# A graph network's layer-0 tile loop: layer-1 products between aggregation groups, transposes ahead of the dense product

## What was changed

- In the step of tile k the first six chunks of tile k-1's layer-1 products stand behind the neighbour groups 3, 4 and 5, two to each (`EARLY = 6`); VectorE adds them before it turns to tile k's neighbour sum.
- The transposes for tile k+1 (`begin`) stand ahead of tile k's dense product, with four chunks behind that. In the last two tiles they stay at the end of the step, and two chunks remain behind the dense product.
- ScalarE's fourth copy of transposed counts stands between the two roots and `g1`, and its copy of `ab` behind the bf16 copy of the counts.
- In the last tile VectorE's fillers between the links of the normalisation are fewer.

```diff
@@ VectorE
                 if prev and cur:
                     eng.wait_ge(sem("wt"), prev[0] + 3)
                     itself(row(wt, prev[0]))
+                    for n in range(EARLY):
+                        lift(n)
...
                 if prev:
-                    for n in range(5 if last else 13):
+                    for n in range(EARLY if cur else 0, EARLY + 2 if last else 13):
                         lift(n)
...
-                    fill(5, 6)
+                    fill(8, 9)
...
-                    fill(7, 8)
+                    fill(10)
...
-                    fill(9, 10, 11, 12)
+                    fill(11, 12)
@@ ScalarE
                 if prev:
+                    roots(prev[0])
+                take(k, 3)
+                if prev:
                     normal(prev[0], g1)
-                take(k, 3)
                 take(k, 4)
...
-                eng.wait_ge(sem("abt"), k + 1)
-                eng.activation(abT[:, :, :].rearrange("p c n -> p (c n)"), pab, ACT.Copy).then_inc(sem("abfree"), 1)
...
                 eng.dma_start(counts_b[bass.ds(k, 1), :, :, :].rearrange("a p j d -> (a p) j d"), cb).then_inc(sem("cb_out"), 16)
+                eng.wait_ge(sem("abt"), k + 1)
+                eng.activation(abT[:, :, :].rearrange("p c n -> p (c n)"), pab, ACT.Copy).then_inc(sem("abfree"), 1)
                 if last:
+                    roots(k)
                     normal(k, hk)
@@ TensorE
             def step(cur, prev, last=False):
+                ending = cur and isinstance(cur[0], int) and cur[0] >= NT - 2
...
                         if g + 3 < 7:
                             turn(k, s, g + 3)
+                        if prev and g in (3, 4, 5):
+                            if g == 3:
+                                eng.wait_ge(sem("g1"), prev[0] + 1)
+                                eng.wait_ge(sem("diag"), prev[0] + 1)
+                            gathered(range(2 * g - 6, 2 * g - 4))
                     mul.then_inc(sem("q"), 1)
...
+                def begin():
+                    eng.wait_ge(sem(f"tk{1 - s}0"), 16 * (r + s) + 16)
+                    for g in range(3):
+                        turn(k + 1, 1 - s, g)
...
                 if prev:
-                    gathered(range(0, 3))
+                    gathered(range(EARLY, EARLY + 3))
                 turn_ab()
-                if prev:
-                    gathered(range(3, 5))
+                if not ending:
+                    begin()
+                elif prev:
+                    gathered(range(EARLY + 3, EARLY + 5))
                 dense()
                 if prev:
-                    gathered(range(5, 13))
-                if not last:
-                    eng.wait_ge(sem(f"tk{1 - s}0"), 16 * (r + s) + 16)
-                    for g in range(3):
-                        turn(k + 1, 1 - s, g)
+                    gathered(range(EARLY + 5 if ending else EARLY + 3, 13))
+                if ending and not last:
+                    begin()
```

More of the change, by code:

```diff
@@ L38 @@
 FIRST_CODE, LATER_CODE = 28, 112
+EARLY = 6
 assert NG * G == EC and P % GS == 0 and SH % SB == 0
@@ L732, in take, with roots @@
                    .then_inc(sem("tv"), 1)
-            def normal(k, to):
+            def roots(k):
                 eng.wait_ge(sem("ss"), k + 1)
@@ L738, in normal @@
                 eng.activation(ln1[:, 0:1], mv1[:, 1:2], ACT.Sqrt, bias=eps[:, :]).then_inc(sem("sd1"), 1)
+            def normal(k, to):
                 eng.wait_ge(sem("ln1"), k + 1)
@@ L860, in step, with gathered @@
             def step(cur, prev, last=False):
+                ending = cur and isinstance(cur[0], int) and cur[0] >= NT - 2
+                def gathered(chunks):
+                    j, z = prev
+                    of, g = (wt, g1) if cur else (tk[:, 0, :, :, 1], hk)
+                    for n in chunks:
+                        eng.wait_ge(sem("af"), 13 * j + max(n + 1, 3))
+                        if n < 12:
+                            mul = mm(pL[:, n % 3, :], g[:, n % 2 * P:n % 2 * P + P], of[:, 4 * (n // 2):4 * (n // 2) + 4, :], True, True)
+                        else:
+                            for o in range(2):
+                                mul = mm(pL[:, 0, o * P:o * P + P], g[:, o * P:o * P + P], of[:, NT - 1, :], True, True)
+                        mul.then_inc(sem("ag"), 1)
                 if cur:
@@ L873, in step @@
                             turn(k, s, g + 3)
-                    mul.then_inc(sem("q"), 1)
[L876 to L886, removed]
+                        if prev and g in (3, 4, 5):
[3 more added lines that the diff above has]
+                            gathered(range(2 * g - 6, 2 * g - 4))
+                    mul.then_inc(sem("q"), 1)
+                def begin():
+                    eng.wait_ge(sem(f"tk{1 - s}0"), 16 * (r + s) + 16)
+                    for g in range(3):
+                        turn(k + 1, 1 - s, g)
                 def turn_ab():
@@ L898, in dense @@
                     mul.then_inc(sem("e"), 1)
-                if prev:
+                if not cur:
                     eng.wait_ge(sem("g1"), prev[0] + 1)
                     eng.wait_ge(sem("diag"), prev[0] + 1)
-                if not cur:
                     gathered(range(13))
```

## The computation

```python
h = relu(layernorm(x))                       # layer 0
t1 = h @ W1
msg = (t1[src] + feat[src] * feat[dst] @ W2) / scale[:, None]
agg = segment_sum(msg, dst)
embed = where(in_cnt > 0, t1 + agg, 0) + b
embed = leaky_relu(embed); embed = embed / max(norm(embed), 1e-12)
x = x + embed
h = relu(layernorm(x))                       # layer 1
h7 = segment_sum((h @ W)[col_sl] * norm[:, None], row_sl) + b
x = x + relu(h7 @ W1 + b1) @ W2 + b2
```

## Where the time went without the edit

| | before |
|---|---|
| time, median of 3 runs | 2206.51 us (2205.33 to 2207.3) |
| profiled execution | 2204.85 us, span 2201.1 us |
| PE busy | 1858.0 us (84%) |
| DVE busy | 1347.5 us (61%) |
| POOL busy | 1084.2 us (49%) |
| ACT busy | 484.8 us (22%) |
| scatters, L377 POOL | 806, mean 1007 ns |

### Profiler output for the unedited kernel

The page is one execution under the profiler, slowest core; times in us unless marked ns, Lnnn a source line. Parts: engine busy times, 40 slices in busy tenths (PEclk is TensorE's granted clock), DMA queues, the critical chain, the costliest instruction groups (busy, mean ns, idle before and its releaser), DMA issues. The chain is left out here.

```text
span 2201.1 us, 23161 instructions
## 1 busy us (share of the span) xinstructions
PE 1858.0 (84%) x7229; PEld 1148.7 (52%) x7239; DVE 1347.5 (61%) x2028; ACT 484.8 (22%) x639; POOL 1084.2 (49%) x1561
## 2 busy tenths in 40 slices
PE   5599768779999999646655599999989999999996
PEld 1178622246777776534433375778863444434443
DVE  7977779854454544223322245656578787878877
ACT  1000110025555555323222252400160000000000
POOL 1888888888788888888888800000004000000000
PEclk9755579899999999878877799999989999999999
DMA  7788850016766666324333362197516555656544
GB/s 283 321 336 328 330 201 9 9 58 232 249 239 239 239 239 239 139 101 164 135 120 129 127 223 84 46 310 219 169 46 170 153 158 166 191 163 177 164 139 131
DMA packets 339274, 394.93 MB, mean 179 GB/s; under 512 B 114448, under 2 KB 320634, under 8 KB 326267
## 3 DMA queue, kind: packets, MB, share of 16 engines
q1 hardware_dynamic: 220297, 306.93, 39.9%
q10 hardware_dynamic: 93110, 86.22, 11.9%
q0 software_dynamic: 25792, 0.88, 1.0%
HBM read 221.43 MB, written 172.51 MB: 179 GB/s over the span
## 5 line engine op out<-in xcount | busy, mean ns | idle before, releaser
L377 POOL DMA_INDIRECT table<-valT,idxT x806 | 811.6, 1007 | 163.6 <-issue 161.4
L2010 PE MATMUL psum<-wgt,big 128*65 128x384 f32 (+4 forms) x1600 | 530.3, 492 | 5.6 <-DVE wgt L1958 5.5
L1958 DVE SCALAR_TENSOR_TENSOR wgt<-ratio,l3q,fcj 128x768 f32<-128x768 f32 (+4 forms) x450 | 418.2, 955 | 92.9 <-PE psum L2010 80.8
L2010 PEld LDWEIGHTS psum<-wgt,big 128*65 128x65 f32 x1600 | 218.8, 138 | 307.9 <-issue 278.5
L789 PE MATMUL psum<-hx,region 128*128 128x257 f32 x1250 | 301.5, 389 | 10.0 <-DVEq L577 5.0
L789 PE MATMUL psum<-region,g 128*128 128x512 f32 (+1 forms) x672 | 270.1, 547 | 1.0 <-DVE big L592 1.0
L592 DVE TENSOR_TENSOR big<-big,psum 128x512 f32<-128x512 f32 (+1 forms) x325 | 209.6, 664 | 86.9 <-PE psum L789 86.4
L375 POOL MEMSET rest<- 128x256 f32 x722 | 237.0, 328 | 48.5 <-issue 48.0
L789 PEld LDWEIGHTS psum<-hx,region 128*128 128x128 f32 x1250 | 235.3, 197 | 42.0 <-ACT region L731 5.7
L857 PE MATMUL psum<-ident,tk 128*128 128x128 f32 x625 | 105.7, 306 | 166.4 <-DMA tk<-table 165.8
L857 PEld LDWEIGHTS psum<-ident,tk 128*128 128x128 f32 x625 | 98.7, 207 | 173.3 <-DMA tk<-table 167.9
(11 more groups left out here) (218 smaller groups left out, 1597.7 us busy)
## 6 DMA issues: line engine op xcount, KB each, us to landing
table<-tk SPq DMA_DIRECT2D x25, 3200.0 KB
fcj<-counts SPq DMA_DIRECT2D x125, 384.0 KB, 3.5
tk<-table SPq DMA_DIRECT2D x25, 1664.0 KB, 13.8
counts<-region ACTq DMA_DIRECT2D x25, 1600.0 KB
tk<-table SPq DMA_DIRECT2D x25, 1536.0 KB, 10.2
fcj<-counts SPq DMA_DIRECT2D x50, 448.0 KB, 3.8
counts_t<-region ACTq DMA_DIRECT2D x25, 800.0 KB
counts_b<-region ACTq DMA_DIRECT2D x25, 800.0 KB
```

Of the source, the lines that this page charges most:

```text
L377: eng.indirect_dma_start(out=table, out_offset=bass.IndirectOffsetOnAxis(idxT[:, c:c + 1], 0), in_=valT[:, c, :], in_offset=None).then_inc ...
L1958: eng.scalar_tensor_tensor(out=wgt[:, n % NW, u, 0:w], in0=rb[:, 2 * i + u, t0 * P:t0 * P + w], scalar=qs[:, k, 2 * i + u:2 * i + u + 1], ...
L2010: last = eng.matmul(acc[p % 2][u][0:FW, b, 0:hi - lo], ftx[:, k, 2 * i + u, :], wgt[:, n % NW, u, lo:hi], start=k == 0, stop=k == NT - 1, ...
```

## Forecast, written ahead of the run

GpSimd's scatters bound the loop until the last table lands at 1268.70, then TensorE's work and its chains of waits. 5.7 + 2.0 + 3.7 - 1.4 = +10 us gave 2216.5 us, range 2210 to 2222.

## On the chip

Change in run time: +0.40%.

| | before | after |
|---|---|---|
| time, median | 2205.98 us (2202.53 to 2208.91, 17 runs) | 2213.83 us (2209.31 to 2233.56, 16 runs) |
| ratio of the means, 95% interval | | 1.0040 [1.0026, 1.0054], +8.8 us (the medians differ by 7.9) |
| profiled execution | 2204.85 us, span 2201.1 | 2216.23 us, span 2212.4 |

Slower by 0.4%. A few single runs of this kernel and of its variants lie about 20 us above their median; they stay in the ratios and widen the intervals.

The account below looks back on a forecast made before the run.

Parts of the forecast that it names:

- the loop's earlier part: Tile loop before the last wait for a table, ending at 1268.70: what is saved there only makes that wait longer.
- the dense product and four chunks: Last scatter-bound tile: 1.7 us of dense product and about 3.5 us of products, partly at low clock, behind the landing: +5.7 us.
- TensorE would wait for the diagonal: Last scatter-bound tile and the next: VectorE's diagonal comes later than TensorE wants it, new waits of 1.5 and 0.5 us.
- the last tile would lose 3.7 us: Last tile: dense product six products later, then normalisation of about 7.3 us with two products left beside it: +3.7 us.
- small gaps that close: A credit for a few small gaps that close in return, perhaps -1.4 us.
- an earlier one, by 11 us: Not-slower case: earlier loads and stores disturb scatters less, last table lands 11 us sooner: 2205.5 us; chances same 0.08, faster 0.03.

## Looking back

### Why the prediction was right

It said: slower, +10 us in the sum, 2216.5 us, range 2210 to 2222. The median is 2213.83 us, the ratio 1.0040 [1.0026, 1.0054], +8.8 us. The main cause of the outcome is the tail of the tile loop, behind the landing of the last table that GpSimd's scatters hold up (the end of TensorE's last wait for a table): from there to the final products, the 13 chunks of the last tile's own layer-1 aggregation, TensorE needs 70.7 us instead of 57.9. What the change does to TensorE in the steps before is swallowed by the next wait for a table. Of the 12.8 us of added path the last tile's part is shown by timed runs: with its step alone in the old order the kernel took 2207.74 us, 5.7 less. The early transposes' part is shown in the traces, but in the time nothing is seen of it, as an earlier landing pays it back. That the sum came close to the measured time is in part luck: it missed costs of some 5 us and a credit of 3.4 us, which nearly cancel.

- **It said that the loop's earlier part does not count, since TensorE waits for the table anyway.** Right for TensorE: two new waits of 47 and 40 us over the loop, for the diagonal of the weights (which the layer-1 products read) and for ScalarE's copy of `ab` (the input of the dense product), and the low clock behind them only shortened the wait for the table from 166 to 56 us. With the transposes back at the end of every step the wait for the diagonal fell to 13 us and the time stayed at 2213.69 us. Wrong in one respect: the landing came earlier, see below.
- **It said that the dense product and four chunks come to stand behind the last landing, +5.7 us.** The traces show +5.1 us. With the transposes put back in that one step the path was 6.2 us shorter than in a control with the same steps written out, and the medians were 2204.05 and 2212.61 us; the intervals of the two ratios overlap ([0.9988, 1.0041] and [1.0022, 1.005]).
- **It said that TensorE would wait for the diagonal, 1.5 and 0.5 us in the last two tiles.** 1.84 and 0.50 us. (The trace calls these two idle times "issue"; the diagonal was done at 1283.45 and 1313.15 us, 0.1 us ahead of the products that use it.)
- **It said that the last tile would lose 3.7 us, since the normalisation is left with two chunks beside it.** Right up to the final products: 5.9 - 1.8 = +4.1 us, and 0.5 of them are the wait for the diagonal just named. What it had no term for comes behind: TensorE, idle for 2.1 and 3.3 us in that stretch, does the first of the final products at the low clock, and they take 13.10 us and not 11.49, +1.6 us. With this step alone in the old order the kernel took 2207.74 us, ratio 1.0014 [1.0005, 1.0022] instead of 1.0040 [1.0026, 1.0054]: 5.7 us less. This is the part of the slowdown that timed runs show most surely.
- **It booked -1.4 us for small gaps that close.** At most 0.2 us of that are seen. From the first neighbour product of the last scatter-bound tile to that of the last tile the stretch grew by 3.5 us, and two waits in it make 3.75: 1.84 us for the diagonal, and 1.91 us for the copy of `ab`, which the prediction did not have. ScalarE's copy of `ab` now stands behind the issue of the store of the bf16 counts, and that issue held ScalarE's queue for 7.4 us. With the transposes and the last tile both in the old order this wait stayed, 2.5 us in the last two tiles, and the kernel took 2208.27 us, ratio 1.0013 (2.9 us more than before).
- **It had no term for the landing, and named an earlier one, by 11 us, as the way in which the kernel would not be slower.** That way exists, but is worth less than 11 us: the last table lands 3.4 us earlier in the profile of the changed kernel. Over one trace each of eight kernels, from GpSimd's first pause in the loop to the landing passed 696.9 to 700.4 us with the transposes at the end and 690.2 to 692.8 with them early. In time the transposes' place alone makes no difference (1.0045 with them back at the end, 1.0040 as changed; 1.0013 and 1.0014 when the last tile's step is the old one). The missing credit (3.4 us), the missing costs (1.6 us of low clock, 1.9 us for the copy of `ab`) and the 1.4 us of gaps that did not close nearly cancelled, and so the sum was close by luck.

ScalarE's queue after, where the store's issue (7.37 us) holds up the copy of `ab`:

```profile
1291.42 7.37 ACTq L782 DMA_DIRECT2D counts_b<-region  x1
1298.84 0.60 ACT L784 ACTIVATE abT<-psum 128x512 f32<-128x512 f32 x1 [7.52 <-issue]
```

Before, the copy came first and the store's issue, 4.77 us, held up nothing:

```profile
1287.66 0.60 ACT L771 ACTIVATE abT<-psum 128x512 f32<-128x512 f32 x1 [2.56 <-PE psum L891]
...
1291.12 4.77 ACTq L777 DMA_DIRECT2D counts_b<-region  x1
```

TensorE after: busy time and granted clock around the final products, which start at 1335.97. Level 0.50 is 1.2 GHz, 1.00 is 2.4 GHz.

```profile
1328.00:1331.00 3.00, 1.01 (x5) 1.00 0.00 0
1331.00:1334.00 3.00, 1.57 (x6) 1.00 0.00 0
1334.00:1337.00 3.00, 1.03 (x3) 1.00 0.02 5
1337.00:1340.00 3.00, 3.00 (x5) 0.50 0.00 0
1340.00:1343.00 3.00, 3.00 (x7) 0.93 0.00 0
```

TensorE had worked for 3.6 us of the nine from 1328 to 1337 when its granted clock fell to 0.50. In the kernel before it was busy for 4.75 of the six from 1320 to 1326, ahead of the same products, and stayed at 1.00. The Trainium skill, "TensorE: Matmul & The Clock Gate", Part 1: The HAM clock gate, says that a hardware block gates TensorE's clock, at half or full rate, by how busy it has been; the two traces agree.

What stays open: that the order shortens GpSimd's pauses rests on three traces against five and on the DMA share at the pauses; no run took the pauses away. That the copy of `ab` behind the store costs the 2.9 us left with both parts undone is read from the trace; no run moved the copy back alone. Nor did a run join what gave time: early transposes in all steps but the one ahead of the last landing, with the last tile's step in the old order.

### What to carry to other kernels

When an engine waits for the same outside event in every round, work taken out of that wait costs only once, behind its last occurrence: measure a reordering from the last landing to the end, and look whether the landing itself has moved, since the order also sets when transfers run. Work that fills a serial chain in the last round is worth more there than ahead of it, also because the filler keeps TensorE's clock up. And a copy that someone waits for belongs ahead of a DMA issue on its queue, not behind it.

### What the runs showed of the hardware

- A DMA issue is not always short: the issue of the store of the bf16 counts took 0.34 to 0.58 us in some steps, and in the others it held ScalarE's queue for 4.77 to 9.06 us in the kernel before and for 7.28 to 8.66 in the changed one; everything behind it in program order waited. Where it took 4.77, 6.26, 7.37 and 7.50 us, the share of the 16 DMA engines was 1.02 to 1.06; where it took 0.34 us in the second half of the loop, between 0 and 0.8.
- GpSimd pauses about every 113 scatters (each with its memset and waits), for 1.17 us with the DMA engines 2% busy and for up to 6.9 us with them full: five pauses took 8.2 to 17.5 us in sum, in a stretch in which scatters set the pace. What they are stays open. Loads of its program would be one reading: the Trainium skill, "Advanced Engine Details and Errata", ISA Cache, gives a line of 16 KB or 256 instructions, and the packets in the page's row "q8 instruction: 35, 0.57, 0.1%" have 0.57 MB / 35 = 16 KB. But the traces do not bear it out: around the five pauses of either kernel (before: 568 to 575, 738.5 to 741.8, 903 to 907, 1068 to 1074.5, 1230 to 1239 us) they have no packet of the two instruction queues, q8 and q14.
